# Three sigmoids of a chunk recurrence as exponential, sum and reciprocal

### What does this kernel compute?

```python
def _mem_loss(p, k_t, v_t):
    W1 = p[:D * D].reshape(D, D)
    W2 = p[D * D:].reshape(D, D)
    pred = jax.nn.silu(k_t @ W1.T) @ W2.T
    return jnp.sum((pred - v_t) ** 2)
...
for c0 in range(0, S, CHUNK):              # CHUNK = 64, S = 1024
    sl = slice(c0, c0 + CHUNK)
    g = _grad_fn(W_state, k[:, sl], v[:, sl]) * GRAD_SCALE
    gn = jnp.maximum(jnp.linalg.norm(g, axis=-1, keepdims=True), EPS)
    g = g * jnp.minimum(MAX_GRAD_NORM / gn, 1.0)
    (S_state, W_state), Wtraj = jax.lax.scan(step, (S_state, W_state), xs)   # momentum and decay, per token
    h = jax.nn.silu(jnp.einsum('btd,btod->bto', q[:, sl], W1t))
    outs.append(jnp.einsum('bto,btpo->btp', h, W2t))
```

### What was edited?

The three Sigmoid activations become Exp with scale -1. Behind each, VectorE clamps the exponential at exp(80), adds 1 and takes the reciprocal, in two instructions with a wait between them, ahead of the product that reads the sigmoid. Both table loads inside the chunk are gone; one table with Ln and Exp is loaded ahead of the loop.

```diff
--- before.py
+++ after.py
@@ -1126,6 +1126,8 @@
         base = sb("base", [P, 3, 2, D])
         momentum_in_w = sb("momentum_in_w", [P, 3, D])
         sigmoid_t = sb("sigmoid_t", [P, C])
+        plus_one = sb("plus_one", [P, C])
+        LIMIT = float(np.exp(80.0))
         hidden_t = sb("hidden_t", [P, 2, C])
         error_t = sb("error_t", [P, C])
         sigmoid, hidden, hidden_sq, hidden_sigmoid, hidden_plus_sigmoid, slope, error, dz, error_scratch, dz_scratch = (
@@ -1143,7 +1145,7 @@
         hq_weighted = sb("hq_weighted", [P, G2, C])
         sigmoid_q, hidden_q, hidden_qa, hidden_qb = (sb(n, [P, C]) for n in ("sigmoid_q", "hidden_q", "hidden_qa", "hidden_qb"))
         names = ("momentum_cleared state_loaded products_issued rows_staged "
-                 "z_t_made z_made sigmoid_t_ready sigmoid_ready hidden_t_ready hidden_ready "
+                 "z_t_made z_made exp_t_ready exp_t_plus_one exp_ready exp_plus_one query_exp query_exp_plus_one sigmoid_t_ready sigmoid_ready hidden_t_ready hidden_ready "
                  "keys_by_queries keys_by_queries_weighted prediction_t_made prediction_made error_t_ready error_ready "
                  "dhidden_made slope_product slope_sum slope_ready hidden_norm_ready "
                  "error_part_ready dz_ready dz_part_ready grad_summed grad_logged grad_rnorm "
@@ -1347,19 +1349,19 @@
             for m, src in ((0, e["mW1T"]), (1, e["mW2T"]), (2, e["mW2"])):
                 for b in range(B):
                     act.dma_start(state[rows(b), 0, m, 0, :], src).then_inc(s["state_loaded"], 16)
-            act.preload_act_table_set(SIGMOID)
+            act.preload_act_table_set(LN_EXP)
 
             def body(c, par, loop=False):
                 R = c - 1
                 if here(c, loop):
                     wait(act, "z_t_made", c)
-                    act.activation(sigmoid_t[:, :], FEATURE[:, 0:C], ACT.Sigmoid).then_inc(s["sigmoid_t_ready"], 1)
+                    act.activation(sigmoid_t[:, :], FEATURE[:, 0:C], ACT.Exp, scale=-1.0).then_inc(s["exp_t_ready"], 1)
                     wait(act, "slope_ready", c - 1, loop)
                     wait(act, "z_made", c)
-                    act.activation(by_g(sigmoid[:, :]), both(TOK, 0, D), ACT.Sigmoid).then_inc(s["sigmoid_ready"], 1)
+                    act.activation(by_g(sigmoid[:, :]), both(TOK, 0, D), ACT.Exp, scale=-1.0).then_inc(s["exp_ready"], 1)
                 if here(R, loop):
                     wait(act, "query_z_made", R)
-                    act.activation(sigmoid_q[:, :], QUERY[:, 0:C], ACT.Sigmoid).then_inc(s["query_sigmoid"], 1)
+                    act.activation(sigmoid_q[:, :], QUERY[:, 0:C], ACT.Exp, scale=-1.0).then_inc(s["query_exp"], 1)
                 if here(c, loop):
                     wait(act, "error_part_ready", c - 1, loop)
                     wait(act, "hidden_ready", c)
@@ -1367,13 +1369,11 @@
                         d = slice(g * D, (g + 1) * D)
                         ins = act.activation(hidden_sq[:, d], hidden[:, d], ACT.Square, accum_out=hidden_norm[:, g:g + 1])
                     ins.then_inc(s["hidden_norm_ready"], 1)
-                    act.preload_act_table_set(LN_EXP)
                     wait(act, "grad_summed", c)
                     act.activation(grad_log[:, :], grad_sq[:, :], ACT.Ln).then_inc(s["grad_logged"], 1)
                     wait(act, "weight_ready", c - 1, loop)
                     wait(act, "grad_logged", c)
                     act.activation(grad_inv[:, :], grad_log[:, :], ACT.Exp, scale=-0.5).then_inc(s["grad_rnorm"], 1)
-                    act.preload_act_table_set(SIGMOID)
                 if here(R, loop):
                     wait(act, "read_made", R)
                     act.activation(RT[:, cols(R)], DH[:, READ:READ + C], ACT.Copy).then_inc(s["read_in_sbuf"], 1)
@@ -1389,8 +1389,16 @@
                 R = c - 1
                 if here(c, loop):
                     wait(dve, "hidden_by_queries", c - 2, loop)
+                    wait(dve, "exp_t_ready", c)
+                    dve.tensor_scalar(plus_one[:, :], sigmoid_t[:, :], LIMIT, 1.0, ALU.min, ALU.add).then_inc(s["exp_t_plus_one"], 1)
+                    wait(dve, "exp_t_plus_one", c)
+                    dve.reciprocal(sigmoid_t[:, :], plus_one[:, :]).then_inc(s["sigmoid_t_ready"], 1)
                     wait(dve, "sigmoid_t_ready", c)
                     TT(hidden_t[:, par, :], FEATURE[:, 0:C], sigmoid_t[:, :], ALU.mult).then_inc(s["hidden_t_ready"], 1)
+                    wait(dve, "exp_ready", c)
+                    dve.tensor_scalar(plus_one[:, :], sigmoid[:, :], LIMIT, 1.0, ALU.min, ALU.add).then_inc(s["exp_plus_one"], 1)
+                    wait(dve, "exp_plus_one", c)
+                    dve.reciprocal(sigmoid[:, :], plus_one[:, :]).then_inc(s["sigmoid_ready"], 1)
                     wait(dve, "sigmoid_ready", c)
                     TT(by_g(hidden[:, :]), both(TOK, 0, D), by_g(sigmoid[:, :]), ALU.mult).then_inc(s["hidden_ready"], 1)
                     wait(dve, "query_z_made", c - 1, loop)
@@ -1402,6 +1410,10 @@
                 if here(R, loop):
                     wait(dve, "query_hidden_a", R - 1, loop)
                     wait(dve, "query_hidden_b", R - 1, loop)
+                    wait(dve, "query_exp", R)
+                    dve.tensor_scalar(plus_one[:, :], sigmoid_q[:, :], LIMIT, 1.0, ALU.min, ALU.add).then_inc(s["query_exp_plus_one"], 1)
+                    wait(dve, "query_exp_plus_one", R)
+                    dve.reciprocal(sigmoid_q[:, :], plus_one[:, :]).then_inc(s["query_sigmoid"], 1)
                     wait(dve, "query_sigmoid", R)
                     TT(hidden_q[:, :], QUERY[:, 0:C], sigmoid_q[:, :], ALU.mult).then_inc(s["query_hidden"], 1)
                 if here(c, loop):
```

### What did one profiled run look like?

How to read it: one execution, slowest core, us unless ns; L and a number is a source line. 1 busy time by engine, 2 the same in 40 slices (tenths; PEclk the granted TensorE clock), 3 DMA queues, 4 the chain that set the end, 5 groups by cost and what they waited for, 6 DMA issues and landing times. The chain is left out here.

```text
span 3444.6 us, 176715 instructions
## 1 busy us (share of the span) xinstructions
PE 3236.4 (94%) x74436; PEld 2429.2 (71%) x74436; DVE 2553.1 (74%) x4323; ACT 2661.5 (77%) x4315; POOL 2975.1 (86%) x1748
## 2 busy tenths in 40 slices
PE   4684899999999999999999999999999999999994
PEld 2463577777777777777777777777777777777773
DVE  6555577777777777777777777777777777777766
ACT  4444578888888888888888888888888888888873
POOL 1335789999999999999999999999999999999981
PEclk9556899999999999999999999999999999999996
DMA  0300111111211111211112111112111112111111
GB/s 28 119 7 25 46 30 32 36 31 37 71 37 30 37 30 46 62 37 30 37 30 62 46 36 31 36 32 73 35 34 33 34 34 55 34 33 35 32 32 55
DMA packets 96151, 137.78 MB, mean 40 GB/s; under 512 B 31840, under 2 KB 41312, under 8 KB 94816
## 3 DMA queue, kind: packets, MB, share of 16 engines
q1 hardware_dynamic: 95520, 136.98, 15.5%
q10 hardware_dynamic: 576, 0.05, 0.0%
HBM read 28.66 MB, written 4.19 MB: 10 GB/s over the span
## 5 line engine op out<-in xcount | busy, mean ns | idle before, releaser
L402 PE MATMUL R<-wqkv,xt 128*128 (+1 forms) x2304 | 1064.8, 599 | 13.2 <-POOL xt L720 13.2
L402 PEld LDWEIGHTS R<-wqkv,xt 128*128 128x128 f32 x2304 | 412.7, 192 | 391.3 <-issue 383.2
L742 POOL TENSOR_TENSOR rotated_q<-normed_q,scaled_tables 128x1024 f32<-128x1024 f32 x192 | 453.8, 2363 | 150.1 <-PE R L414 141.3
L744 POOL TENSOR_TENSOR normed_q<-normed_q,scaled_tables 128x1024 f32<-128x1024 f32 x192 | 455.0, 2370 | 15.1
L728 POOL TENSOR_TENSOR normed_k<-normed_k,scaled_tables 128x1024 f32<-128x1024 f32 x192 | 455.4, 2372 | 0.0
L737 POOL TENSOR_TENSOR rotated_k<-rotated_k,normed_k 128x1024 f32<-128x1024 f32 x192 | 454.2, 2366 | 0.1
L726 POOL TENSOR_TENSOR rotated_q<-rotated_q,normed_q 128x1024 f32<-128x1024 f32 x192 | 452.8, 2358 | 0.0
L724 POOL TENSOR_TENSOR rotated_k<-normed_k,scaled_tables 128x1024 f32<-128x1024 f32 x192 | 452.8, 2358 | 0.0
L431 PEld LDWEIGHTS b<-attn_out_t,wo 128*128 128x128 f32 x3072 | 376.2, 193 | 93.2 <-issue 93.2
L584 ACT ACTIVATE probs_t<-R 128x1024 f32<-128x1024 f32 x192 | 196.5, 1024 | 264.7 <-PE R L414 264.7
L431 PE MATMUL b<-attn_out_t,wo 128*128 128x128 f32 x3072 | 377.6, 277 | 2.1 <-issue 2.1
(11 more groups left out here) (272 smaller groups left out, 6773.6 us busy)
## 6 DMA issues: line engine op xcount, KB each, us to landing
values_ring<-values_raw SPq DMA_DIRECT2D x1536, 64.0 KB
wqkv<-in_Wqkv SPq DMA_DIRECT2D x6, 1536.0 KB, 6.8
MS<-in_hidden SPq DMA_DIRECT2D x2, 2048.0 KB, 8.5
wo<-in_Wo SPq DMA_DIRECT2D x6, 512.0 KB, 4.0
keys_t<-in_zeros SPq DMA_DIRECT2D x5, 512.0 KB, 4.2
w<-in_W SPq DMA_DIRECT2D x1, 2304.0 KB, 14.0
tab<-in_rotary SPq DMA_DIRECT2D x1, 2048.0 KB, 16.6
x_mid<-MS SPq DMA_DIRECT2D x8, 256.0 KB, 2.0
```

The lines of the kernel that those rows point to most:

```text
L402: mm = pe.matmul(region[:, 512 * h:512 * h + 512], x_tile[:, par, :], wf[:, bass.ds(o, 512)], start=True, stop=True)
L742: pool.tensor_tensor(Q4(rotated_q[:, :]), swapped(normed_q[:, :]), table(par, 1), ALU.mult).then_inc(s["q_sin"], 1)
L744: pool.tensor_tensor(Q4(normed_q[:, :]), Q4(normed_q[:, :]), table(par, 0), ALU.mult).then_inc(s["q_cos"], 1)
```

### How fast was the old version?

| | |
|---|---|
| Time, median of 3 runs | 3442.37 us (3438.62 to 3443.03) |
| Time of the profiled execution | 3446.39 us |
| Its span | 3444.6 us |
| Busy over the span: PE, PEld, DVE, ACT, POOL | 94%, 71%, 74%, 77%, 86% |
| `sigmoid_t` of the first and of the last chunk starts at | 104.0 and 215.8 us |
| From 103 to 221 us: busy PE, DVE, ACT, POOL | 97.75, 74.18, 69.17, 47.63 us of 118 |
| From 103 to 221 us: granted clock of TensorE | 0.50 of full speed |
| ACT_TABLE_LOAD at L1370 and at L1376 | 16 times each, 1283 ns each |
| ACTIVATE sigmoid_t, 128 x 64 | 16 times, 223 ns each |
| grad_sq (L1433), VectorE on 128 x 2 | 0.16 us |
| dz_w (L1446) of two chunks in succession starts at | 162.03 and 169.35 us |

### Did it help?

The kernel now needs 0.73% more time.

| | before | after |
|---|---|---|
| Time, median | 3441.11 us (4 runs, 3438.62 to 3443.03) | 3465.81 us (4 runs, 3463.75 to 3468.53) |
| Ratio to before, 95% interval | | 1.0073 (1.0055 to 1.0090), which is 25 us (19 to 31) |
| Span of the profiled execution | 3444.6 us | 3464.3 us |
| `sigmoid_t` of the first and of the last chunk | 104.0 and 215.8 us | 106.0 and 239.0 us |
| Steady chunk, mean of ten | 7.32 us | 8.95 us |

The change made the kernel slower by 25 us. The steady chunk is longer by 1.63 us, and there are sixteen chunks. ScalarE lost its table loads and waits longer instead, as its timeline of one chunk after the change shows, to be set beside the earlier trace rows.

A forecast was written before the change was run, and what follows sets the result against it. The prediction took a chain of small dependent steps across TensorE, ScalarE and VectorE as the bound, no engine full. Per chunk 2.85 less 0.6 leaves 2.2 us, times 16: 35 us, giving 3477 us, 8 in 10 between 3465 and 3489.

The forecast's parts named there:

- That the table loads give nothing back: In each chunk on ScalarE: two removed loads of 1.28 us, 41 us in all, lie off the chain and return nothing.
- the case that could have made the change free: Logarithm and next sigmoid truly wait for loads: 41 us return, cover 35, near 3436 us; faster 0.02, same 0.02.
- That an exponential costs what a sigmoid cost: On ScalarE in each chunk: the exponentials should cost what the sigmoids cost.
- The price of one sigmoid on VectorE, 0.95 us: On VectorE: about 0.35 for the sum plus 0.6 for the reciprocal; three sigmoids add 2.85 us per chunk.
- That 0.6 us per chunk is absorbed: VectorE's idle time of 0.20 ahead of hidden and 0.42 ahead of kq_weighted absorbs 0.6 us per chunk.
- The sum: Over the chunk recurrence: 2.85 us added less 0.6 absorbed leaves 2.2 per chunk, times 16: 35 us.

### Why the forecast came out on the right side and too high

**The cause.** Six VectorE instructions per chunk went into a chain that VectorE runs in order, and lengthened a steady chunk from 7.32 to 8.95 us. With these six added and both table loads left where they were, the kernel took 3466.77 us, as slow as the changed kernel's 3465.81; with the loads removed and nothing added it took 3439.04 against 3441.01 before. The surplus comes from the VectorE instructions.

**That the table loads give nothing back: right.** The forecast read two waits: the logarithm waited 1.21 us for VectorE's gradient sum after the first load had ended, and the sigmoid waited 1.24 us for TensorE after the second, with one copy of 0.22 in between. In the kernel with the loads removed and nothing added the first wait was 2.52, the second 1.88, and the time the same (-1 us, -4 to +2). So the case that could have made the change free, 41 us of loads coming back, didn't arise. The Trainium skill, page "ScalarE: Activation LUTs", section "Table sets: the hidden batching unit", gives the rule to batch activations by table set, not by function. The changed kernel follows it to the full; here the loads ran in time in which ScalarE waited anyway, and the rule saved nothing.

**That an exponential costs what a sigmoid cost: right.** 0.22 us each.

**The price of one sigmoid on VectorE, 0.95 us: too high.** The forecast was 0.35 for the sum and 0.6 for the reciprocal. Measured in steps from start to start it was 0.22 to 0.25 for the sum and 0.59 for the reciprocal, 0.82 on average, 2.46 for three instead of 2.85. So nearly all of the miss is in the sum. It took 0.18 to 0.21 where 0.22 had been put, and the gap ahead of an instruction that reads the result of the one in front, put at 0.13 to 0.15 from the 0.15 between dz and dz_scratch, measured 0.04 here (a reciprocal starting at 168.87 and lasting 0.55, its reader starting at 169.46). That the reciprocal's step came out right is luck: its duration on 64 columns was estimated at 0.5 and took 0.553, its gap was put too wide, and 0.5 and 0.13 were added up to 0.6 where they make 0.63. Another pair in the loop had the small gap all along. In the timeline of VectorE in the kernel before, error_w waits for error_mix:

```profile
162.24 0.28 DVE L1448 TENSOR_TENSOR error_mix<-error,last_mix 128x128 f32<-128x128 f32 x1
162.56 0.29 DVE L1450 SCALAR_TENSOR_TENSOR error_w<-grad_inv,error_mix 128x128 f32<-128x128 f32 x1
```

Its gap is 162.56 - 162.24 - 0.28 = 0.04. The wrong analogue was taken. The wide gaps, 0.15 ahead of dz_scratch and 0.13 ahead of error_scratch, stand before instructions that also add up their output; whether that is the reason was not tried.

**That 0.6 us per chunk is absorbed: too little.** The forecast counted only the two idle times that the profile gives in brackets, 0.20 ahead of hidden and 0.42 ahead of kq_weighted. Start to start and without the new instructions, the step to hidden shrank from 0.43 to 0.14, the one to kq_weighted from 0.65 to 0.18, those to error_t and error from 0.28 and 0.29 to 0.21 and 0.17; with 0.02 of smaller ones that is 0.97. The two parts of the norm ahead of dz took 0.12 more. Net 0.85. That the order absorbs the first additions was shown by a kernel with the three sums alone: three steps of at least 0.22 made the steady chunk only 0.22 longer (7.54 us).

**The sum.** Forecast: 2.2 us per chunk, 35 in all, 3477 us, with a range from 3465 to 3489. Measured: 1.63 per chunk, 26 in all if every chunk were a steady one. Of the 9 us between, 6 belong to the price (16 x 0.39) and 4 to the absorbing (16 x 0.25), less rounding. Both misses went the same way, and the measured 3465.81 lies only 0.8 us above the lower end of the range, less than the changed kernel varies from run to run (3463.75 to 3468.53). The mechanism was right; that the time stayed in the range was luck.

**One chunk behaved otherwise.** From the first sigmoid_t to the last the changed kernel takes 21.2 us longer, where fifteen chunks at 1.63 make 24.5. The third chunk of the kernel before took 10.06 us instead of 7.32, with this wait on TensorE, from its timeline:

```profile
126.59 0.26 PE L1339 MATMUL pair<-hidden,error_w 64*32 64x32 f32 x1 [2.49 <-issue]
```

"issue" is a wait for nothing that the profile shows. In the changed kernel that chunk took 8.99 and had no such wait; nor did it in the kernels with the six added and the loads kept (8.97), with the reciprocals alone (8.37) or with the sums alone (7.79); with the loads alone removed the wait was there (1.93). So up to 2.7 us of the surplus were saved once. What TensorE waits for is open. The DMA engines were 0.98 busy in that chunk before, but with the sums alone they were 0.99 busy and there was no wait. It is also the first chunk of the kernel's loop, as the two ahead of it are written out, and in every trace one packet of 16 KB on the DMA queue for instructions (q8) is seen in it. In the two kernels with the wait the packet came late, 6.1 us into the chunk before (at 124.1) and 5.6 with the loads removed (at 123.2), each time some 2.4 us ahead of the matmul that ended the wait (at 126.59 and 125.60). In the other four it came 3.3 to 3.9 us into the chunk, at least 2.7 us ahead of the first matmul at that line. This fits a wait for instructions, but no run changed anything to test it.

The stages outside the chunks were not touched by the change, and they vary: the first sigmoid_t started between 103.9 and 107.1 us in the six profiles. Such shifts of a few us are inside the interval of 19 to 31 us.

### What carries over to other kernels?

Before an engine's table loads are traded for work elsewhere, read what the first instruction behind each load that the chain needs waits for: if it still waits for another engine when the load has ended, the load is free. Here 41 us of loads were worth nothing while 2.46 us of VectorE steps per chunk, placed ahead of everything that the chunk needs, cost 1.6. In a chain of small instructions price an addition by its step from start to start beside a neighbour of the same kind, not by the largest gap in sight, and count what shrinks in the old order's steps, not only the idle times in brackets. The three sums, 0.7 us of steps per chunk, cost 0.22 alone; put on top of the reciprocals they cost their full 0.7 (chunks of 8.23 and 8.95).

### What did the runs show of the hardware?

VectorE's reciprocal took 243 ns on 16 columns and 553 ns on 64: 310 / 48 = 6.5 ns per column. If the time grows evenly with the columns, that leaves a fixed part of 0.14 us, an estimate from these two sizes; three quarters of the 553 ns then come from the columns. The sum took 184 to 214 ns on the same 64.

A table load took 1283 ns. In the kernel with the six instructions and the loads kept, the activation ahead of a load ended 0.02 us before it (165.52 + 0.20 = 165.72, and the load at 165.74), and the one behind it, which nothing else held, started 0.02 us after its end (165.74 + 1.28 = 167.02, and RT at 167.04). The Trainium skill, page "ScalarE: Activation LUTs", section "What ACT_TABLE_LOAD costs", gives the same ~1283 ns and adds a drain of ~1380 ns for a switch. The load's time agrees; no such drain shows ahead of it or behind it here, and the measurement decides.
